# 16-head attention in two passes: row minima first, then score tiles with the keys on the partitions, the table entering six of 32 tiles by fp32 products with the identity

### What is the reference?

```python
q, k, v = heads(x @ Wq + bq), heads(x @ Wk + bk), heads(x @ Wv + bv)   # (2, 16, 1024, 16)
A = dense * (1e30 * (count == 0) - log(max(count, 1))) + lam * (1 - prior_mask)   # (2, 1024, 1024), subtracted; dense, lam per batch
p = softmax(q @ k.T / 4 - A, axis=-1)
y = (p @ v) @ Wo + bo
```

### Which lines change?

In stage E, a group G is now 4 heads of 512 queries (16 groups, 16 units each), a block i is 512 queries of all heads (4 blocks).

First pass, 16 steps per group: scores as before, and the VectorE operation now keeps only the minima (its 128x1024 result goes to a scratch tile in bf16). After 16 units the minima become 20 - min, split in three bf16 parts, are turned to rows by small products, and are written by DMA to 12 more partitions of Q6.

Second pass, 21 steps behind, two tiles a step (n = 0 to 511): the score product again with the operands swapped (keys on the partitions, 512 queries as columns), over 108 partitions so that 20 - min is added, and one Sigmoid of 128x512 from PSUM in place of Exp (far below zero they agree). The table enters in one of two ways:

- 6 of 32 tiles of a group ("pe"): four fp32 products of the 128x128 table blocks, as weights, with the identity as the moving operand, into the same PSUM bank ahead of the score product.
- 26 of 32 tiles: the result is multiplied by W, which is Sigmoid(-A - 20), made once a block from 28 transposes of the table; 6 tiles by VectorE, 20 by GpSimd.

The value products take 512 columns in place of 128 (512 calls in place of 2048). The transposes of L1894 and the copies of L1989 and L2075 are gone. The table with the mask in it is made in stage D (GpSimd and VectorE) and stored per batch, 8 MB in place of 4 MB; stage E only loads it.

Cut to its core, the diff is:

```diff
 # stage D
+        def unmasked(r):                     # GpSimd
+            for b in range(B):
+                e.tensor_scalar(Ad_sb[b], PMn[r % 2], NLD[:, b:b + 1], LD_[:, b:b + 1], ALU.mult, ALU.add).then_inc(s_off, 1)
         def differ(r):                       # VectorE
-            e.tensor_tensor(lbt, lbt, lbw, ALU.subtract).then_inc(s_diff, 1)
+            then(e.tensor_tensor(lbt, lbt, lbw, ALU.subtract))
+            for b in range(B):
+                e.scalar_tensor_tensor(out=Ad_sb[b], in0=lbt, scalar=SP_[:, b:b + 1], in1=Ad_sb[b], op0=ALU.mult, op1=ALU.add).then_inc(s_bias, 1)
 # stage E
+    LAG, VL = 21, 4
+    NS = NZ + 32
+    ring = Ring(..., [4, 5, 6])
+    def again(s):
+        v = s - LAG
+        return (2 * v, 2 * v + 1) if 0 <= v < NZ else ()
+    def tile_of(n):
+        return n // 32, n % 32 // 4, n % 4
+    def weighted_by(n):
+        _, k, hl = tile_of(n)
+        if k == 3 or (k == 7 and hl in (0, 2)):
+            return "pe"
+        return "dve" if hl == 3 and k != 7 else "pool"
 # TensorE
         def scores(z):
             w.wait_ge(s_ttr, z - 1)
...
-        def turn(z):
-            w.wait_ge(s_exp, z + 1)
-            for g in range(2):
-                for j in range(4):
-                    h = e.transpose(PS[:, i, P * j:P * j + P], Sb[z % 3][...], ident)
+        def score_t(n):
+            b = group(("s", n))
+            own = weighted_by(n) == "pe"
+            if own:
+                part_in(w, i, kk)
+                for t in range(4):
+                    e.matmul(PS[:, b, P * t:P * t + P], AF[:, t, kk, :], ident, start=t == 0, stop=False)
+            w.wait_ge(s_m, 16 * G + 16)
+            e.matmul(PS[:, b, :], K6[0:108, 4 * g4 + hl, P * k:P * k + P], Q6[G % 3][0:108, hl, :], start=not own, stop=True).then_inc(ring.sem, 1)
+        def mask(i, t, half):
+            for j, k in enumerate((4, 5, 6, 7) if half else (0, 1, 2)):
+                h = e.transpose(PS[:, b, P * j:P * j + P], A4[:, t, P * k:P * k + P], ident)
+        def values(G, k):
+            for hl in range(4):
+                n = 32 * G + 4 * k + hl
+                weighted(w, n)
+                h = e.matmul(PS[32 * hl:32 * hl + 17, OBK, :], V4[b][:, k, 4 * g4 + hl, :], Pt[n % 16], start=k == 0, stop=k == 7)
+        for s in range(NS):
+            tiles = again(s)
+            if tiles:
+                score_t(tiles[0])
+            if s < NZ:
+                scores(s)
+            if tiles:
+                score_t(tiles[1])
+            if summed(s):
+                values(*summed(s))
...
 # ScalarE
-            e.activation(Sb[z % 3], Sb[z % 3], ACT.Exp, bias=mr[:, z % 4:z % 4 + 1], scale=-1.0).then_inc(s_exp, 1)
+            h = e.activation(Pt[n % 16], PS[:, i, :], ACT.Sigmoid, scale=-1.0)     # bias=c20 for the "pe" tiles
 # VectorE
-            e.tensor_tensor_reduce(Sb[z % 3], ps, Ab[m % 2], 1.0, 3e38, ALU.add, ALU.min, mr[...]).then_inc(s_ttr, 1)
+            e.tensor_tensor_reduce(junk[z % 2], ps, A4[:, t, :], 1.0, 3e38, ALU.add, ALU.min, mr[...]).then_inc(s_ttr, 1)
 # VectorE and GpSimd
+        def weigh(n):
+            e.tensor_tensor(Pt[n % 16], Pt[n % 16], W[G // 4 % 2][:, WI[k], :], ALU.mult)
 # SyncE
+        def get_rows(G):
+            e.dma_start(Q6[G % 3][96:108], Mrow[G % 2][0:12].unsqueeze(1).broadcast_to([12, 4, 512])).then_inc(s_m, 16)
```

More of the change, by code:

```diff
@@ L1096, in phase_d @@
     more = arena.up(1024)
+    PMn = [arena.up(512).bitcast(U8) for _ in range(2)]
     oneP = [z.bitcast(BF16).rearrange("p (g x) -> p g x", x=P) for z in (late[:, 0:1024], late[:, 1024:2048], more)]
+    Ad_sb = [flat(z) for z in C1]
+    ub = K.ub
+    SP_, LD_, NLD = ub[:, 4:6], ub[:, 6:8], ub[:, 8:10]
     xgT = [xr0[:, 1024 * j:1024 * j + 1024].rearrange("p (c s) -> p c s", c=2) for j in range(2)]
@@ L1648, in pool, with then, penalty @@
         e.tensor_tensor(hi2[:, :, 1, :].rearrange("p (k t) j -> p k t j", k=2), hi1.rearrange("p (k t) j -> p k t j", k=2), t128, ALU.mult).then_inc(s_hi_t, 1)
+        def then(ins):
+            own.after(own.step(ins))
+        def penalty():
+            w.wait_ge(s_pexp, 2)
+            then(e.tensor_scalar(ub[:, 2:4], ub[:, 2:4], 10.0, None, ALU.mult))
+            then(e.tensor_scalar(SP_, ub[:, 2:4], 1.0, None, ALU.is_ge))
+            then(e.tensor_scalar(ub[:, 2:4], ub[:, 2:4], 1.0, None, ALU.min))
+            then(e.tensor_scalar(LD_, SP_, -1.0, 1.0, ALU.mult, ALU.add))
+            then(e.tensor_tensor(LD_, LD_, ub[:, 2:4], ALU.mult))
+            then(e.tensor_scalar(NLD, LD_, -1.0, None, ALU.mult))
+        def unmasked(r):
+            w.wait_ge(s_pk, 48 + 16 * r)
+            for b in range(B):
+                if r:
+                    w.wait_ge(s_lb[b], 16 * r)
+                e.tensor_scalar(Ad_sb[b], PMn[r % 2], NLD[:, b:b + 1], LD_[:, b:b + 1], ALU.mult, ALU.add).then_inc(s_off, 1)
         w.wait_ge(s_c1, 80)
@@ L1680, in phase_e @@
[L1680 to L1690, removed]
@@ new lines, in phase_e @@
+    A4 = arena.up(4 * S).rearrange("p (t k) -> p t k", t=4)
+    W.append(arena.up(7 * 512).rearrange("p (k s) -> p k s", k=7))
+    K6 = arena.up(8 * S).bitcast(BF16).rearrange("p (h s) -> p h s", h=16)
+    Q6 = [arena.up(S).bitcast(BF16).rearrange("p (h s) -> p h s", h=4) for _ in range(3)]
+    Mrow = [arena.up(256).bitcast(BF16) for _ in range(2)]
+    junk = [arena.up(512).bitcast(BF16)]
+    AF = arena.up(S).rearrange("p (t k x) -> p t k x", t=4, k=2)
+    mr = [arena.up(16) for _ in range(2)]
@@ new lines, in phase_e @@
+    mx, mres = arena.up(16), arena.up(16)
+    mp = arena.up(24).bitcast(BF16).rearrange("p (t h) -> p t h", t=4)
+    rc = arena.up(16).rearrange("p (t h) -> p t h", t=4)
+    arena.lo = 38582
+    P_ = arena.up(8 * S)
+    Pt = [P_[:, 512 * j:512 * j + 512] for j in range(16)]
+    OT.append(arena.up(512))
+    bqs, c20 = arena.up(2), arena.up(1)
+    identb = arena.up(P // 2).bitcast(BF16)
+    arena.lo = 47624
+    K.f_band, K.f_space, K.f_load = arena.up(896), arena.span(f_space, f_space + 6 * S).up(6 * S), None
@@ L1699, in phase_e @@
     bvb = Oc_[:, 6 * D:7 * D]
[L1700 to L1704, removed]
+    xT4 = X4T
@@ L1714, in phase_e @@
+    s_sc, s_ttr, s_val, s_ot, s_wp, s_wd = (
+        K.sem("e_" + n) for n in ("scores", "biased", "values", "ot", "weighted_pool", "weighted_dve"))
     s_fp = [[K.sem(f"e_parts{o}{c}") for c in range(2)] for o in range(4)]
     s_k6 = [K.sem(f"e_k{j}") for j in range(4)]
-    s_q6 = [K.sem(f"e_q{j}") for j in range(2)]
-    s_ab = [K.sem(f"e_a{j}") for j in range(2)]
+    s_q6 = [K.sem(f"e_q{j}") for j in range(3)]
+    s_a = [K.sem(f"e_a{j}") for j in range(2)]
+    s_af, s_m = K.sem("e_af"), K.sem("e_m")
@@ L1744, in stored @@
             w.wait_ge(s_fp[o][c], 48)
[L1747 to L1764, removed]
-        return None
@@ L1767, in phase_e, with closing @@
[L1767 to L1774, removed]
+    def closing(s):
+        for i in range(NB):
+            at, gap = (64 * i + 95, 3) if i < NB - 1 else (64 * i + 92, 1)
+            if (s - at) % gap == 0 and 0 <= (s - at) // gap < 4:
+                return i, (s - at) // gap
+        return None
@@ new lines, in mask_turn, with at_group, row_turn, gathered @@
+    def mask_turn(s):
+        i, r = s // 64, s % 64
+        return (i, r // 4, r % 4 - 2) if i < NB and r < 16 and r % 4 >= 2 else None
+    def at_group(s, off):
+        return (s - off) // 16 if s >= off and (s - off) % 16 == 0 and (s - off) // 16 < NG else None
+    def row_turn(s):
+        return at_group(s, 17)
+    def gathered(s):
+        return at_group(s, LAG + VL + 18)
+    def summed(s):
+        v = s - LAG - VL
+        return (v // 16, v % 16 // 2) if 0 <= v < NZ and v % 2 else None
@@ new lines, in part_in, with weighted @@
+    def part_in(w, i, kk):
+        w.wait_ge(s_af, 32 * i + 16 * kk + 16 if i else 32)
+    N_BY = {"dve": [0], "pool": [0], "pe": [0]}
+    for n in range(2 * NZ):
+        for k in N_BY:
+            N_BY[k].append(N_BY[k][-1] + (weighted_by(n) == k))
+    def weighted(w, n):
+        w.wait_ge(*ring.emptied(("s", n)))
+        w.wait_ge(s_wp, N_BY["pool"][n + 1])
+        w.wait_ge(s_wd, N_BY["dve"][n + 1])
+    for s in range(NS):
+        for n in again(s):
+            ring.plan(("s", n), "act")
+        if mask_turn(s):
+            ring.plan(("w",) + mask_turn(s), "act")
+        if row_turn(s) is not None:
+            ring.plan(("m", row_turn(s)), "act")
+        if gathered(s) is not None:
+            ring.plan(("g", gathered(s)), "dve")
+        if closing(s):
+            ring.plan(("c",) + closing(s), "act")
@@ L1815, in sp @@
         e.dma_start(bvb, a["L1_cond_bv"].partition_broadcast(P)).then_inc(s_w, 16)
-        get_bias(0)
+        e.dma_start(K6[96:108].rearrange("p h s -> p (h s)").bitcast(F32), a["k_pick"]).then_inc(s_w, 16)
+        for t in range(3):
+            get_table(0, t)
         for c in range(2):
@@ L1823, in sp @@
             get_k(0, g4)
+        get_q(1)
```

(214 more changed lines are left out.)

258 lines of the change are left out of this document (118 added, 140 removed).

### What does the profiler show before the change?

The page is one execution under the profiler, slowest core; times in us unless marked ns, Lnnn a source line. Parts: engine busy times, 40 slices in busy tenths (PEclk is TensorE's granted clock), DMA queues, the critical chain, the costliest instruction groups (busy, mean ns, idle before and its releaser), DMA issues.

```text
span 1819.5 us, 41280 instructions
## 1 busy us (share of the span) xinstructions
PE 1775.7 (98%) x17114; PEld 1277.6 (70%) x17114; DVE 1077.6 (59%) x2325; ACT 924.8 (51%) x1697; POOL 536.8 (30%) x962
## 2 busy tenths in 40 slices
PE   7999999999999999999999999999999999999998
PEld 3567677656766657777777777766777777777776
DVE  4676733361342268889888788834555544445445
ACT  2413232213343147888888888845555544445522
POOL 3352220041100451211121111014545544445512
PEclk8999999999999999999999999999999999999999
DMA  6100003023353586410103101000000000010001
GB/s 194 26 24 2 4 1 135 10 71 118 116 182 102 169 221 143 76 42 22 42 22 105 39 22 42 2 24 2 2 2 2 2 1 2 2 31 2 2 1 47
DMA packets 90492, 93.55 MB, mean 51 GB/s; under 512 B 35330, under 2 KB 75714, under 8 KB 90178
## 3 DMA queue, kind: packets, MB, share of 16 engines
q1 hardware_dynamic: 84050, 79.13, 15.5%
q0 software_dynamic: 3456, 9.44, 2.0%
q10 hardware_dynamic: 2800, 2.34, 0.4%
HBM read 67.82 MB, written 23.07 MB: 50 GB/s over the span
## 4 chain that ended last, share of the span: by engine, by line
PE 91%; DVE 4%; ACT 2%; DMA 1%; issue 1%; POOL 0%; SPq 0%; DVEq 0%; ACTq 0%
PE PS L1894 13%; PE PS L1262 8%; PE PS L1908 7%; PE PS L1271 7%; PE PS L2237 6%; PE PS L1885 6%; PE PS L2315 5%; PE PS L2292 4%; PE PS L2242 3%; PE PS L2276 3%; PE PS L614 3%; PE PS L706 2%; PE PS L2322 2%; PE PS L565 2%; PE PS L2354 2%; PE PS L713 2%
## 5 line engine op out<-in xcount | busy, mean ns | idle before, releaser
L2068 DVE CUSTOM_DVE_ANT_0 arena<-PS,arena 128x1024 f32<-128x1024 f32 x256 | 311.9, 1219 | 56.1 <-PE PS L1885 55.4
L1993 ACT ACTIVATE arena<-arena 128x1024 f32<-128x1024 f32 x256 | 297.0, 1160 | 7.2 <-DVE arena L2068 6.8
L1894 PE MATMUL PS<-arena 128*128 128x128 f32 x2048 | 277.3, 278 | 1.2 <-ACT arena L1993 1.0
L1894 PEld LDWEIGHTS PS<-arena 128*128 128x128 f32 x2048 | 227.8, 141 | 60.8 <-issue 26.5
L2519 POOL TENSOR_SCALAR arena<-arena 128x384 f32<-128x384 f32 (+1 forms) x256 | 142.8, 569 | 252.1 <-DVE arena L2428 252.1
L2400 ACT ACTIVATE arena<-arena 128x385 f32<-128x385 f32 (+1 forms) x256 | 151.4, 593 | 128.7 <-DVE arena L2437 128.7
L1989 ACT COPY arena<-PS 128x512 f32<-128x512 f32 x298 | 169.9, 585 | 58.8 <-PE PS L1894 56.2
L1885 PE MATMUL PS<-arena 96*128 96x512 bf16 x512 | 153.4, 380 | 0.9 <-DVE arena L2068 0.5
L2437 DVE CUSTOM_DVE_ANT_0 arena<-PS,arena 128x384 f32<-128x384 f32 (+1 forms) x256 | 123.2, 538 | 52.3 <-PE PS L2279 39.9
L2075 DVE COPY arena<-PS 128x512 f32<-128x512 f32 x214 | 146.9, 687 | 1.9 <-PE PS L1894 1.8
L1262 PE MATMUL PS<-arena 128*128 128x512 f32 x320 | 142.8, 604 | 1.7 <-ACT arena L1414 1.0
(11 more groups left out here) (342 smaller groups left out, 3026.7 us busy)
## 6 DMA issues: line engine op xcount, KB each, us to landing
arena<-in_L_ffn_W SPq DMA_DIRECT2D x16, 1024.0 KB, 7.4
arena<-prior SPq DMA_DIRECT2D x16, 512.0 KB, 4.2
parts<-arena SPq DMA_DIRECT2D x24, 256.0 KB, 5.5
arena<-parts SPq DMA_DIRECT2D x96, 64.0 KB, 2.9
arena<-parts SPq DMA_DIRECT2D x48, 128.0 KB, 8.4
prior<-arena SPq DMA_DIRECT2D x4, 1024.0 KB, 5.6
ye<-arena SPq DMA_DIRECT2D x7, 512.0 KB, 3.0
ya<-arena SPq DMA_DIRECT2D x7, 512.0 KB, 4.9
```

What stands on the lines that cost most here:

```text
L1894: h = e.transpose(PS[:, i, P * j:P * j + P], Sb[z % 3][:, 512 * g + P * j:512 * g + P * j + P], ident)
L1993: e.activation(Sb[z % 3], Sb[z % 3], ACT.Exp, bias=mr[:, z % 4:z % 4 + 1], scale=-1.0).then_inc(s_exp, 1)
L2068: e.tensor_tensor_reduce(Sb[z % 3], ps, Ab[m % 2], 1.0, 3e38, ALU.add, ALU.min, mr[:, z % 4:z % 4 + 1]).then_inc(s_ttr, 1)
```

### What were the times without the change?

| | us |
|---|---|
| median of 3 runs (lowest to highest) | 1824.27 (1821.35 to 1832.99) |
| span of the profiled execution | 1819.5 |
| PE busy | 1775.7 (98%) |
| DVE busy | 1077.6 (59%) |
| ACT busy | 924.8 (51%) |
| POOL busy | 536.8 (30%) |
| first to last score product of stage E (L1885) | 689.1 to 1189.2 |

### What did the forecast say?

Stage E was taken as TensorE-bound; head steps 27, full steps 418, tail 31, values and closing 10 and some 12 gave 498 us against 503. With 2 us more loading, about 1822, likeliest 1815 us, range 1780 to 1862.

### Faster or slower?

The kernel now needs 6.7% more time.

| | before | after |
|---|---|---|
| median (lowest to highest), us | 1824.49 (1821.35 to 1832.99) | 1947.11 (1944.33 to 1949.15) |
| span of the profiled execution | 1819.5 | 1943.7 |
| start of that span to the first score product | 689.1 | 696.1 |
| first to last score product | 500.1 | 582.0 |
| last score product to the end | 630.3 | 665.6 |

The ratio is 1.0668, with a 95% interval of 1.0639 to 1.0696: the changed kernel is slower by 123 us. Of the 124.2 us between the two profiled spans, 81.9 lie between the first and last score product, 35.3 behind it and 7.0 ahead of it.

What follows compares the result with a forecast made beforehand.

Steps and rivals of the forecast that it cites:

- the sum's last term of the loop: Stage E loop: some 12 us for W's transposes and for waits on the row DMA, within 498 us.
- a multiplication of at most 0.69: VectorE in six of eight step pairs: two minima operations of 1.22 us plus this multiplication, about 3.1 us.
- GpSimd three multiplications at half of 2383 ns: GpSimd in the six step pairs without identity products: three multiplications, 3.6 us in all.
- The forecast's strongest way to the slower side: Stage E: no TensorE/VectorE overlap across uneven pairs, 2 us row DMA wait per group; group 33 us, kernel about 1880.
- TensorE's pace: Stage E: TensorE needs 1.76 us per unit, about 450 us in all; uneven pairs make it 1.78 per step.
- the 50 us that the change should have saved on TensorE: Stage E: TensorE needs about 450 us in all, 50 less than before; not all expected to be seen.
- 31 us of tail steps and 10 of values and closing: End of stage E: 21 tail steps at GpSimd's pace, 31 us, then values and closing, 10 us.
- the 503 us given for the kernel before: Stage E: the earlier kernel's time, against which the changed loop's summed 498 us was set.

### Why was the prediction wrong?

The forecast was 1815 us, between 1780 and 1862, with a chance of 0.26 for slower by over 1%; 1947.11 us were measured.

**The main cause.** Once in each of 16 groups VectorE runs five dependent operations on 16 columns, to split the minima into bf16 parts. In all groups but the first, GpSimd multiplies 128x512 tiles meanwhile. Of these 75 operations 71 began while such a multiplication was running, took about 1.2 us in place of 0.18, and ended 0.03 to 0.05 us behind it; the other four met none and took 0.19 us. In the gap between two of the five GpSimd began its next multiplication, so the wait was paid anew each time. The small row products at the head of TensorE's in-order queue waited 73.7 us for the five in all, and in the group whose clock was read, TensorE fell to half speed during the wait and stayed there for 5.4 us behind it. Making GpSimd stand still for just these operations, with nothing else changed, brought the kernel from 1947.1 to 1849.6 us: 97.5 of the 123 us. With GpSimd's multiplications taken out altogether it took 1837.4 us (one run).

**The step that failed** is the sum's last term of the loop, "some 12 for W's transposes and for waits on the row DMA", together with the assumption under "a multiplication of at most 0.69" and "GpSimd three multiplications at half of 2383 ns": VectorE and GpSimd were each priced from rows in which the other hardly competed for SBUF. The split of the minima was not priced as a step of its own. It comes to 5 x 0.18 us a group when GpSimd is quiet, and to 6 us when it is not. VectorE's multiplications, priced at 0.69 at most, took 1.13, and GpSimd's, priced at 1.19, 1.36. The minima operation, which reads PSUM and one SBUF tile, kept its 1.22 us beside a busy GpSimd.

The Trainium skill, "SBUF — State Buffer", section "Who interferes with whom", has this as a rule: VectorE with two SBUF inputs, or in a mode that uses both its ports, and GpSimd take a shared pair of ports for a whole instruction each, and VectorE with at most one SBUF input and outside those modes is left alone. The traces agree for the two subtractions, which have two inputs from SBUF (0.18 and 0.19 against 1.18 and 1.19 us), and for the minima operation (1.22 us either way). The other three of the five have one input from SBUF and waited as well (0.17 to 0.19 against 1.20 to 1.24 us); that fits the rule if they run in such a mode, which no run here shows.

**The forecast's strongest way to the slower side** was too short in size and had another mechanism: it put 33 us to a group and 1880 us to the kernel, from TensorE and VectorE that don't overlap across steps with uneven TensorE work, and a wait of 2 us for the row DMA. The loop took 582.0 us for 16 groups, 36.4 each. There is a wait at each group's start, but it is for VectorE's split and not for the DMA, and it is dearer for the clock: with TensorE kept busy through the wait by products of no use, the clock stayed at 1.00 and 25.6 us came back. The Trainium skill, "TensorE: Matmul & The Clock Gate", Part 1, has the engine at 1.2 GHz when it has been idle and at 2.4 once busy again; here the trace has 4.6 us of standing, and then the granted clock at 0.50 for 5.4 us of work.

**TensorE's pace was mis-sized too.** The forecast was 1.76 us of TensorE work per step and 1.78 in the full loop; with GpSimd's multiplications out, TensorE was busy for 378 of 380 us and a step took 1.95 us, against 1.98 for a unit of the kernel before in the same window. The difference can be named from the chain of waits. The largest piece is 0.10 us a step for the transposes and fp32 products that gather the heads and multiply by Wo: the forecast put such work only behind the loop. The values take 0.98 us per two steps (0.45 per step were forecast), which is 0.04 more, and the tile product behind them 0.32 in place of 0.22, another 0.04. Each two score or tile products take 0.44 in place of 0.43, which is 0.02 a step. The identity products cost 0.36 in place of 0.38, and W's transposes with the row products 0.07 as forecast. Over 235 steps 0.17 us is 40 us, so that the 50 us that the change should have saved on TensorE were nearly all gone before any contention. From its first score product to the next stage the kernel with GpSimd's multiplications out took 528.5 us, against 521.6 before.

**The parts around the loop.** The forecast put 31 us of tail steps and 10 of values and closing behind the loop. From the last score product of the first pass to the first product of the next stage it was 54.7 us (1278.1 to 1332.8), and 44.1 with GpSimd's multiplications out, so that term was nearly right but for the contention. What it was compared with was not: the 503 us given for the kernel before end at 1192, three microseconds behind its last score product, where that kernel too needed 21.5 us (1189.2 to 1210.7) to get to the next stage. The loop began 7.0 us later, where 2 were forecast. Of these, 2.8 are there already at a group of products some 40 us ahead of the loop (it starts at 649.7 in place of 647.0), and 2.9 more come where TensorE then waits 4.3 us for VectorE, 1.4 before; which part of the change brings them was not tried. With the identity products left out the kernel was 62.5 us faster than with them, of the 0.38 x 256 = 97 us that they were put at; part of the rest turned into waits for VectorE. They were a known price and no part of the miss.

### What carries over to other kernels?

When work moves to GpSimd beside a busy VectorE, price every VectorE operation that takes its inputs from SBUF alone with the length of the GpSimd instruction it may meet, as an upper side, and count the dependent small ones one by one: here five of 0.18 us became 6 us. Look then at what stands in an in-order queue behind that chain; a fence of one wait, which keeps GpSimd still for 1.7 us a group, was worth 97.5 us here. And where a change takes TensorE work away and adds other work, list every product of a step first and compare what a step takes at full occupancy before and after: here it was 1.98 and 1.95 us, so next to nothing was to be gained in the best case.

### What did the runs show of the hardware?

- A VectorE operation on 128x16 numbers from SBUF (a tensor-scalar, casts to a strided bf16 view, a subtraction) took 0.17 to 0.19 us with GpSimd idle and 1.18 to 1.24 us (medians) beside GpSimd's 128x512 fp32 multiplications, whose shortest is 1.25 us. Of 75 of them, the 71 that began during a GpSimd multiplication all ended 0.03 to 0.05 us behind it, and GpSimd's next one had begun about 0.1 us before VectorE's next operation of the dependent chain.
- VectorE's 128x512 multiplication took 0.69 us with GpSimd's multiplications out and up to 1.84 us beside GpSimd; GpSimd's went from 1.25 up to 1.81 us. The minima operation, from PSUM and SBUF, took 1.22 us in every run, with GpSimd's multiplications and without.
- TensorE's granted clock fell to 0.50 during a stand of 4.6 us and stayed there for 5.4 us of work, which by estimate took 2.7 us longer for it; with the engine kept busy in the wait it stayed at 1.00.
